# Start of a fused embedding, cross-network and MLP kernel: the first tile placed by TensorE, later steps for the next tile's pairs

### Which function is being tuned?

```python
e = jnp.stack([tbl_0[ids[:, 0]], ..., tbl_38[ids[:, 38]]], axis=1)      # (1024, 39, 16)
...
x0 = xk = e
for W in [f0, f1, f2]:           # (39*39, 128), (128*39, 128), (128*39, 128)
    z = jnp.einsum('bfd,bgd->bfgd', x0, xk).reshape(b, f * g, d)
    cur = jnp.einsum('bpd,pm->bmd', z, W)
    outs.append(cur)
    xk = cur
z = jnp.sum(jnp.concatenate(outs, axis=1), axis=-1)
h = jnp.concatenate([z, dense_ctx], axis=1)
h = jnp.maximum(h @ W_top1 + b_top1, 0.0)        # (400, 512)
h = jnp.maximum(h @ W_top2 + b_top2, 0.0)        # (512, 256)
return h @ W_top3                                # (1024, 1)
```

### What was edited?

- Tile 0 is gathered by field, with eleven transfers of 117 rows (three groups of samples) into `emb_first`. TensorE places the rows with a 0/1 matrix into a bank (`place_first`), and ScalarE copies the bank to `x_rep`; tile 0 isn't stored to DRAM. `shift_end` makes `x_end` in the same way.
- The indices of the other tiles, `ident` and the shift matrix are loaded behind `w1`; the shift matrix has 39 rows, and VectorE clears the other rows.
- The low part of `w1` is split in seven pieces: for the first 2,560 columns ScalarE copies the high part into five banks, and VectorE subtracts from there.
- The loads of `partners` come in two halves with semaphores of their own, the loads of `x_end` between them, and `x_diag` is cleared and loaded later.
- During tile 0 the pairs of tile 1 begin at step 8, not 3, each is summed 5 steps later, not 7, and `cur1` is copied at step 38, not 35.
- GpSimd issues nine of tile 2's ten gathers, adds the first block's parts, and then issues the tenth.

```diff
-WARM_UP = 14
+WARM_UP = 10
...
-S_PAIR = [3 + 4 * k for k in range(PAIRK)]
-S_HIGH = [x + 1 for x in S_PAIR]
-S_LOW = [x + 2 for x in S_PAIR]
-S_SUM = [x + 7 for x in S_PAIR]
-S_XBANK = 1
-S_XEND = S_PAIR[FULL - 1] + 2
+class Steps:
+
+
+    def __init__(self, begin, lag):
+        self.pair = [begin + 4 * k for k in range(PAIRK)]
+        self.high = [x + 1 for x in self.pair]
+        self.low = [x + 2 for x in self.pair]
+        self.sum = [x + lag for x in self.pair]
+        self.x_bank = begin - 2
+        self.x_end = self.pair[FULL - 1] + 2
+        self.cur1 = self.sum[-1] + 1
+
+
+LATE = PAIRK // 2
+S_USUAL, S_BEGIN = Steps(3, 7), Steps(8, 5)
 S_X = 17
+FIRST_OF_TWO = 9
...
+FIRST = -(-TILE_B // REP)
+FIRST_EARLY = 8
...
+        w1_banks = [x_bank, pairs, gx_bank, pieces[1], pieces[2]]
+        w1_steps = [(w1_raw[0][0], w1_raw[0][1], w1_loaded[0])] + [
+            (parts[1][:, a:b, :], slice((PARTS + a) * H, (PARTS + b) * H), w1_loaded[1])
+            for a, b in ((0, half // 2), (half // 2, half))]
+
...
-            sp.dma_start(ids[:], t["ids"]).then_inc(ids_loaded, 16)
-            sp.dma_start(first_row[:], t["first_row"]).then_inc(first_row_loaded, 16)
-            sp.dma_start(ident[:], t["ident"]).then_inc(const_loaded, 16)
-            sp.dma_start(take_low[:], t["take_low"]).then_inc(const_loaded, 16)
+            sp.dma_start(ids_first[:], t["ids_first"]).then_inc(ids_first_loaded, 16)
+            sp.dma_start(take_low[:], t["take_low"]).then_inc(take_low_loaded, 16)
             sp.dma_start(w0_raw, t["w0"].rearrange("(k p) m -> p k m", p=P)).then_inc(w0_loaded, 16)
             sp.dma_start(w0_swapped, t["w0_swapped"].rearrange("(k p) m -> p k m", p=P)).then_inc(w0_loaded, 16)
             for (part, cols), loaded in zip(w1_raw, w1_loaded):
                 sp.dma_start(part, t["w1"][cols, :].rearrange("(f g) m -> g f m", g=H)).then_inc(loaded, 16)
-            sp.dma_start(shift_rows, t["shift_rows"]).then_inc(const_loaded, 16)
+            sp.dma_start(place_rows[0:REP * F], t["place_rows"]).then_inc(place_loaded, 16)
+            sp.wait_ge(shift_cleared, 1)
+            sp.dma_start(shift_rows[0:F], t["shift_rows"]).then_inc(shift_loaded, 16)
+            sp.dma_start(ident[:], t["ident"]).then_inc(shift_loaded, 16)
+            sp.dma_start(ids[:], t["ids"]).then_inc(ids_loaded, 16)
+            sp.dma_start(first_row[:], t["first_row"]).then_inc(first_row_loaded, 16)
...
+            def load_end(tile, i):
...
+                first = x_wide[bass.ds(tile, 1), 0:F, :].rearrange("o r c -> (o r) c")
                 end = first[SPARE:SPARE + 1, :]
                 src = bass.AP(end.tensor, end.offset, [[0, END_SHIFTS], [COLS, END_FIELDS], [1, COLS]])
                 for r in range(REP):
                     sp.dma_start(x_end[i % 2][r * END:(r + 1) * END, :], src).then_inc(x_end_loaded[i % 2], 16)
-                sp.wait_ge(wide_stored, (tile + 1) * WIDE_STORES * 16)
-
-            def load_partners(tile, i):
...
+            def load_partners(tile, i, a, b, loaded):
+                if tile == 2 and a == 0:
                     sp.wait_ge(pairs_lo_ready, PAIRK)
+                sp.wait_ge(wide_stored, tile * WIDE_STORES * 16)
                 flat = x_wide[bass.ds(tile, 1), :, :]
...
+                    src = bass.AP(flat.tensor, flat.offset + (r + a * REP) * COLS,
+                                  [[COLS, F], [REP * COLS, b - a], [1, COLS]])
+                    sp.dma_start(partners[i % 2][r * F:(r + 1) * F, a:b, :], src).then_inc(loaded[i % 2], 16)
+                src = bass.AP(flat.tensor, flat.offset + (WHOLE_SHIFTS + a) * COLS,
+                              [[COLS, SPARE], [COLS, b - a], [1, COLS]])
+                sp.dma_start(partners[i % 2][REP * F:P, a:b, :], src).then_inc(loaded[i % 2], 16)
...
+            def load_late(tile, i):
+                load_end(tile, i)
+                load_partners(tile, i, LATE, FULL, partners_late)
...
-            store_tile(0, 0)
-            load_x(0, 0)
             store_tile(1, 1)
             load_x(1, 1)
             sp.wait_ge(w0_lo_ready, 1)
-            load_partners(1, 1)
-            sp.wait_ge(diag_cleared, 2)
-            load_diag(0, 0)
+            load_partners(1, 1, 0, LATE, partners_loaded)
+            load_late(1, 1)
...
-                        load_partners(tile + 2, (i + 2) % TILES)
+                        load_partners(tile + 2, (i + 2) % TILES, 0, LATE, partners_loaded)
+                        load_late(tile + 2, (i + 2) % TILES)
+                    if first and i == 0:
+                        sp.wait_ge(diag_cleared, 2)
+                        load_diag(0, 0)
...
+            def gather_first():
+
+                pool.wait_ge(ids_first_loaded, 16)
+                pool.tensor_tensor(rows_first[:], ids_first[:, 0, :], ids_first[:, 1, :], ALU.add).then_inc(rows_ready, 1)
+                pool.wait_ge(rows_ready, 1)
+                for j in range(FIRST):
+                    pool.indirect_dma_start(
+                        emb_first[:, j, :], None, t["table"],
+                        bass.IndirectOffsetOnAxis(ap=rows_first[:, j:j + 1], axis=0)
+                    ).then_inc(first_gathered[0 if j < FIRST_EARLY else 1], 16)
...
+            gather_first()
             pool.wait_ge(ids_loaded, 16)
             pool.wait_ge(first_row_loaded, 16)
-            for tile in range(2):
-                find_rows(tile, tile)
-                for j in range(GATHERS):
-                    gather(tile, tile, j)
-            for i in range(2):
-                pool.memset(x_diag[i][:], 0.0).then_inc(diag_cleared, 1)
+            find_rows(1, 1)
+            for j in range(GATHERS):
+                gather(1, 1, j)
             find_rows(2, 2)
-            for j in range(GATHERS):
+            for j in range(FIRST_OF_TWO):
                 gather(2, 2, j)
-            find_rows(3, 3)
...
             def quad(u, first, last):
...
                 for n in range(BLOCKS):
...
+                    if first and n == 0:
+                        add_parts(u, n)
+                        for j in range(FIRST_OF_TWO, GATHERS):
+                            gather(2, 2, j)
+                        find_rows(3, 3)
+                    if first and n in (1, 2):
+                        pool.memset(x_diag[n - 1][:], 0.0).then_inc(diag_cleared, 1)
...
-            for (part, cols), loaded in zip(w1_raw, w1_loaded):
+            for part, cols, loaded in w1_steps:
                 act.wait_ge(loaded, 16)
                 nc.scalar.activation(w1_hi[:, cols], part.rearrange("p f m -> p (f m)"), ACT.Copy
                                      ).then_inc(w1_hi_ready, 1)
+                if loaded is w1_loaded[0]:
+                    act.wait_ge(w1_hi_ready, 1)
+                    for c, dst in enumerate(w1_banks):
+                        nc.scalar.activation(dst[:], w1_hi[:, c * 512:(c + 1) * 512].bitcast(FP32), ACT.Copy
+                                             ).then_inc(w1_hi_banked, 1)
+            act.wait_ge(x_first_made, 1)
+            nc.scalar.activation(x_rep[0][:], x_first[:], ACT.Copy).then_inc(x_first_ready, 1)
             act.wait_ge(ones_set, TILES)
             copy_x_cols(0, 0)
             for k in range(PAIRK):
                 take_pairs_high(0, 0, k)
+                if k == 2:
+                    act.wait_ge(x_end_first_made, 1)
+                    nc.scalar.activation(x_end[0][:], x_end_first[0:LAST_ROWS, :], ACT.Copy
+                                         ).then_inc(x_end_first_ready, 1)
             copy_cur1_hi(0, 0)
...
+                    dve.wait_ge(partners_loaded[i % 2], (tile + i % 2) * 8 * PARTNER_LOADS)
+                if k == LATE:
+                    dve.wait_ge(partners_late[i % 2], (tile + i % 2) * 8 * LATE_LOADS)
...
+            nc.vector.memset(start_rows[:, 0:(PAIRK + 1) * P], 0.0).then_inc(shift_cleared, 1)
             dve.wait_ge(w0_loaded, 2 * 16)
             nc.vector.tensor_tensor(w0_raw, w0_raw, w0_swapped, ALU.add).then_inc(w0_summed, 1)
-            dve.wait_ge(const_loaded, 3 * 16)
+            dve.wait_ge(take_low_loaded, 16)
             dve.wait_ge(w0_hi_ready, 1)
...
-            for n, (part, cols) in enumerate(w1_raw):
+            for c, hi in enumerate(w1_banks):
+                dve.wait_ge(w1_hi_banked, c + 1)
+                last = nc.vector.tensor_tensor(w1_lo[:, c * 512:(c + 1) * 512],
+                                               w1_raw[0][0].rearrange("p f m -> p (f m)")[:, c * 512:(c + 1) * 512],
+                                               hi[:], ALU.subtract)
+            last.then_inc(w1_lo_ready, 1)
+            for n, (part, cols, _) in list(enumerate(w1_steps))[1:]:
...
-                    pe.wait_ge(x_rep_loaded[0], 16 * X_LOADS)
+                    pe.wait_ge(x_first_ready, 1)
...
+            def place_first(early):
+
+                pe.wait_ge(first_gathered[early], 16 * (FIRST_EARLY if early == 0 else FIRST - FIRST_EARLY))
```

(101 more changed lines are left out.)

30 lines of the change are left out of this document (13 added, 17 removed).

### What did one profiled run look like?

The page is one execution under the profiler, slowest core; times in us unless marked ns, Lnnn a source line. Parts: engine busy times, 40 slices in busy tenths (PEclk is TensorE's granted clock), DMA queues, the critical chain, the costliest instruction groups (busy, mean ns, idle before and its releaser), DMA issues.

```text
span 1277.6 us, 21969 instructions
## 1 busy us (share of the span) xinstructions
PE 1242.5 (97%) x5909; PEld 1009.5 (79%) x5909; DVE 1054.5 (83%) x3210; ACT 951.9 (75%) x3112; POOL 957.4 (75%) x745
## 2 busy tenths in 40 slices
PE   3699999999999999999999999999999999999998
PEld 2477788888788887888878888788878888788887
DVE  3499999788987899788897798978899788987884
ACT  2388888678876788777886788867888678877773
POOL 7588888678886888867886778877888678884552
PEclk9899999999999999999999999999999999999999
DMA  6573333322333332323333133332233332333000
GB/s 155 106 208 84 80 82 83 81 55 52 71 76 82 80 70 54 65 64 83 81 75 69 33 76 83 83 80 43 51 77 83 80 74 51 59 76 74 3 2 1
DMA packets 137182, 92.02 MB, mean 72 GB/s; under 512 B 92355, under 2 KB 100035, under 8 KB 136718
## 3 DMA queue, kind: packets, MB, share of 16 engines
q1 hardware_dynamic: 126819, 87.99, 29.9%
q0 software_dynamic: 10240, 2.64, 2.6%
HBM read 84.08 MB, written 3.87 MB: 69 GB/s over the span
## 4 chain that ended last, share of the span: by engine, by line
PE 93%; DVE 2%; POOL 2%; issue 1%; DMA 1%; SPq 1%; ACT 0%; DVEq 0%; ACTq 0%; POOLq 0%
PE pieces L783 23%; PE pieces L785 22%; PE pieces L784 22%; PE cur_bank L809 6%; PE gx_bank L797 5%; PE cur_bank L767 4%; PE cur_bank L765 3%; PE cur_bank L766 3%; POOL emb L372 2%; DVE parts L599 1%; PE cur_bank L835 1%; PE gx_bank L737 1%; DMA partners<-x_wide 1%; PE cur_bank L819 1%; PE cur_bank L820 0%
## 5 line engine op out<-in xcount | busy, mean ns | idle before, releaser
L443 ACT ACTIVATE parts<-pieces,x_cols 128x128 f32<-128x128 f32 x2560 | 728.0, 373 | 236.4 <-PE pieces L785 174.6
L599 DVE SCALAR_TENSOR_TENSOR parts<-pieces,x_cols,parts 128x128 f32<-128x128 f32 x2432 | 685.6, 345 | 177.1 <-PE pieces L785 126.0
L783 PE MATMUL pieces<-w_hi,cur_hi 128*128 128x512 f32 (+1 forms) x1280 | 543.5, 425 | 10.0 <-issue 7.1
L784 PE MATMUL pieces<-w_lo,cur_hi 128*128 128x512 f32 (+1 forms) x1280 | 498.9, 390 | 0.0
L785 PE MATMUL pieces<-w_hi,cur_lo 128*128 128x512 f32 (+1 forms) x1280 | 498.9, 390 | 0.0
L381 POOL TENSOR_TENSOR parts<-parts 128x1024 f32<-128x1024 f32 x127 | 304.8, 2400 | 185.8 <-DVE parts L599 181.8
L372 POOL DMA_INDIRECT emb<-in_table,rows x320 | 312.0, 975 | 81.9 <-issue 67.9
L783 PEld LDWEIGHTS pieces<-w_hi,cur_hi 128*128 128x128 f32 x1280 | 241.9, 189 | 69.4 <-issue 11.5
L785 PEld LDWEIGHTS pieces<-w_hi,cur_lo 128*128 128x128 f32 x1280 | 241.2, 188 | 51.6
L784 PEld LDWEIGHTS pieces<-w_lo,cur_hi 128*128 128x128 f32 x1280 | 242.1, 189 | 50.2
L386 POOL TENSOR_TENSOR tails<-parts 128x512 f32<-128x512 f32 x127 | 164.3, 1294 | 18.1
(11 more groups left out here) (90 smaller groups left out, 634.5 us busy)
## 6 DMA issues: line engine op xcount, KB each, us to landing
partners<-x_wide SPq DMA_DIRECT2D x93, 468.0 KB
x_end<-x_wide SPq DMA_DIRECT2D x96, 80.0 KB
x_rep<-x_wide SPq DMA_DIRECT2D x96, 78.0 KB
partners<-x_wide SPq DMA_DIRECT2D x93, 80.0 KB
emb<-in_table,rows POOLq DMA_INDIRECT x320
x_diag<-x_cols SPq DMA_DIRECT2D x256, 10.0 KB
partners<-x_wide SPq DMA_DIRECT2D x31, 132.0 KB
x_wide<-emb SPq DMA_DIRECT2D x32, 80.0 KB
```

The source lines that it names most:

```text
L443: last = nc.scalar.activation(parts[n % 2][:, 4 * i + r, :], src[:, r * H:(r + 1) * H], ACT.Copy, scale=x_cols[n // 4][:, n % 4, f:f + 1])
L599: nc.vector.scalar_tensor_tensor(acc, src[:, r * H:(r + 1) * H], x_cols[n // 4][:, n % 4, f:f + 1], acc, ALU.mult, ALU.add).then_inc(acc_d ...
L783: nc.tensor.matmul(dst[:, 0:width], hi[:, cols], w1_hi[:, ws], start=True, stop=False)
L784: nc.tensor.matmul(dst[:, 0:width], hi[:, cols], w1_lo[:, ws], start=False, stop=False)
```

### How long did it take before?

| what | before |
|---|---|
| time, median of 3 runs | 1279.15 us (1278.62 to 1280.03) |
| time of the profiled execution | 1279.35 us |
| its span | 1277.6 us |
| TensorE (PE) busy | 1242.5 us, 97% |
| VectorE (DVE) busy | 1054.5 us, 83% |
| GpSimd (POOL) busy | 957.4 us, 75% |
| ScalarE (ACT) busy | 951.9 us, 75% |

### Did it help?

The edit hardly moved the run time (-0.42%).

| what | before | after |
|---|---|---|
| time, median | 1279.69 us (1278.62 to 1280.25, 6 runs) | 1274.22 us (1273.63 to 1274.57, 6 runs) |
| ratio to before | | 0.9958 (95%: 0.9945 to 0.9970) |
| span of the profiled execution | 1277.6 us | 1272.3 us |
| TensorE busy | 1242.5 us | 1245.4 us |

The change made the kernel faster by 5.5 us (1279.69 - 1274.22), a bit over half of the 9.7 us that were forecast, and the time lies 0.2 us above the range.

The account below looks back on a forecast made before the run. TensorE, busy nearly without a gap from the second tile on, was taken as the bound, so time saved at the start comes off one for one: 1279.15 - 2.8 (start) - 6.9 (tile 0's steps) = 1269.5 us, range 1265.5 to 1274.

Parts of the forecast that it names:

- The stall in tile 0 is a wait for partners that land late: Tile 0's steps: tile 1's pairs stand at step 3, their partners land only at 53.05 us; TensorE idles some 8 us.
- 1 to 2 us of wait and no fall of the clock there: Tile 0, pairs at step 8 and half the partners enough to start: the wait left, with TensorE's clock staying whole.
- The second layer starts 2.8 us earlier: Start of the kernel, without the store to DRAM and load back: second layer near 38.3 us instead of 41.10.
- until about 21.5 us: Start: shifting waits for ScalarE's high part of w1, five bank copies, the rest of w1 and the x_rep copy.
- The late copy of cur1 makes a new gap of about 2 us: End of tile 0: cur1 copied at step 38 of 40 leaves little cover before tile 1, costing about 2 us.
- 2.8 us from the start and 6.9 us from tile 0's steps: Whole kernel: both gains taken off 1279.15 us, giving 1269.5 us; tile 0's steps were put at net some 7 us.
- 8 and 3.4 us that go: Tile 0's steps: some 8 us of TensorE idle time, and 3.4 us from running at 1.2 GHz until past 60 us.
- The way to the other side: Tile 1's gathers wait for indices behind w1, partners land later, TensorE stalls and halves its clock: about 1281 us; slower 3%.

### Why the direction was right and the size was not

**The main cause of the gain.** In the kernel before, VectorE, in its fixed order, cannot go on in tile 0 until the partners of tile 1's first pair have landed; that pair started at 56.06 us, and TensorE idled some 8 us and then ran at 0.50 of its clock until past 60 us. Loading the partners in two halves, with the pairs waiting for the first only, ends this: on the kernel before, with only the loads of x_end moved between the halves beside it, it gives 1267.40 us (ratio 0.9900, 0.9884 to 0.9917), 12.9 us less. With the partners loaded whole in the changed kernel, 1279.66 us are left (1.0002, 0.9992 to 1.0011), no gain at all; there VectorE waited 5.86 us right ahead of the pair, and TensorE idled 5.21 us. One thing in the stall of before stays open: its longest idle time of TensorE, 6.09 us, ended with VectorE's work on step 3, which stands ahead of the pair and started at 52.44 us though its matmuls had ended at 44.1 us. The Trainium skill says why half a load can be used only with a count of its own: by "DMA: Bandwidth & Descriptors", section "Why a DMA increments its semaphore by 16 and not by 1", only the full count says that all data landed. No run here waits for a part of one count; with a count for each half the first pair starts at 44.96 us, and at 56.06 us with one count for the whole.

**The measured 5.5 us** are this gain less what the rest of the change costs: 7.4 us when each time is set against the kernel before on its own chip (12.9 - 5.5), 6.8 us by the medians alone (1274.22 - 1267.40). The runs do not split this cost into a clean sum, but they show three parts of it. The sizes are rough, as the ratios' intervals overlap in each of the three, though the executions lie apart. The later steps, added to the halves alone, cost 2.9 us (1270.25 us). The indices behind the weights cost 1.6 us (1273.06 against 1271.48 us, both with the usual steps). The clearing of x_diag and its loads, put back early in the changed kernel, gave 1.9 us (1272.32 us against 1274.22).

Point by point:

- *The stall in tile 0 is a wait for partners that land late; with the pairs at step 8 and half of the partners enough, 1 to 2 us of wait and no fall of the clock there.* Right in the main (step 3's late start, above, was not in it): VectorE's first pair started at 48.09 us, TensorE did not idle at it, and the clock stayed at 1.00 from 54 to 60 us. But the cure was credited to the halves and the later steps together. With the usual steps in the changed kernel TensorE did idle 3.25 us for the pair, and the clock fell, and still the time was 1273.06 us: the later steps took that idle time away and cost as much at the end of the tile. With the indices loaded first again and the usual steps they are not needed: the pair then started at 45.11 us without a wait.
- *The second layer starts 2.8 us earlier.* This step failed: it started at 40.96 us, 0.14 us earlier. The forecast waited for ScalarE (until about 21.5 us), but in TensorE's queue eight warm-up matmuls and the second placing of tile 0's rows stood in front, so that x_rep was copied only at 23.31 us. The first shift was 0.91 us earlier than before (24.15 against 25.06 us), and one more shift left 0.13 us of that at the first sum over pairs (31.18 against 31.31). And most of the 2.8 us would not have counted: without those eight warm-ups the second layer started at 38.75 us, 2.2 us earlier, and the kernel took 1273.91 us. VectorE's first pair started at 47.94 us, where it had been 48.09, since the partners had not moved; TensorE idled 1.56 us for it, and tile 1 began only 0.15 us earlier (78.82 against 78.97). The forecast added two gains that lie on parallel paths to the same pair.
- *The late copy of cur1 makes a new gap of about 2 us.* The mechanism was right, its size off: the gap was 3.78 us, with another of 1.12 us at 67.8 us, and the clock fell to 1.2 GHz after it, for which nothing was set down. The late copy alone gives 2.12 us (the later steps on the halves alone). The rest is two small additions of VectorE that stand ahead of cur1's low part: put behind it, the gap is 1.92 us and the time 1271.32 us. They took 0.92 and 1.24 us, where 0.43 and 0.29 us are their length with GpSimd at other work. GpSimd was adding at the same time (1.28 us from 74.66 and 1.26 us from 76.09 us), since by the second block it was 4.65 us later with its additions than in the run with the halves alone: three gathers and a clearing of x_diag stood before them. By the Trainium skill ("GPSIMD Engine Reference", section "Specifications") GpSimd's way to SBUF is shared with VectorE where VectorE has two SBUF inputs, as these additions have; the traces agree.
- *Sum: 2.8 us from the start and 6.9 us from tile 0's steps.* The start gave 0.14 us. The forecast's own terms for tile 0's steps (8 and 3.4 us that go, less 1 to 2 us of wait and about 2 us of gap) come to 7.4 to 8.4 us and not to 6.9. Tile 0's steps took 38.0 us (40.96 to 78.97) instead of 44.5 (41.10 to 85.57), 6.5 us less: the gaps were 4.9 us (3.78 + 1.12) and not 2, so 11.4 us (6.5 + 4.9) went, as reckoned, and the wait at the first pair did not come. Of the 6.6 us at tile 1's start (85.57 - 78.97) 5.3 us are in the span. Tile 1, with the halved clock, took back 0.4 us (36.34 against 35.95 us). The other 0.9 us went in small parts over the later tiles (the lead was 6.2 us at tile 2 and 5.3 us at the last). With the halves alone the lead was 12.6 us at tile 2 and 12.8 us at the last tile, so something else in the change costs this; the runs do not show what.
- *The way to the other side: tile 1's gathers wait for indices behind the weights.* They did: they started at 21.05 us instead of 16.99. It made the gain smaller and did not turn it into a loss, as step 8 is reached only at about 48 us, when the half has just landed.

### What carries over to other kernels?

Where an engine in fixed order waits for a large load of which it first needs a part, split the load and its count before anything else is moved: here that gave 12.9 us, and the schedule built around it gave about 7 us back. Find every path that ends at the same wait before adding up gains; a start 2.2 us earlier changed the time by nothing that these runs resolve while the partners landed when they did. Work that is moved "off the path" of an engine (a clearing, the last gather) can come back when that engine then runs late and its additions fall together with another engine's.

### What did the runs show of the hardware that was not expected?

- In the trace of before, and in no other here, ScalarE and VectorE started steps 2 to 4 of tile 0 up to 9.2 us after their matmuls had ended (their idle times of 7.54 and 7.99 us are put down to "remote" and "issue"), while the loads of partners were under way. It does not come back with the x_diag transfers in their old place, nor with whole loads in the changed kernel; the two together, as before had them, were not tried there. Its cause stays open, and so does whether it delayed the landing itself, which with whole loads in the changed kernel came about 3 us earlier (53.13 against 56.06 us).
- VectorE's additions of 128x256 and 128x128 took 0.41 to 0.43 and 0.27 to 0.29 us by themselves. Beside GpSimd's additions they took up to 1.32 and 1.27 us in the changed kernel, and up to 1.44 us (128x256, the usual steps) over all traces.
- The clock fell after shorter idle times than the 6.09 us of before, and their length alone does not tell when: after 2.12 us without a matmul in the run with the later steps on the halves alone, the granted clock was below 1.00 as follows (stretches of that run).

```profile
72.00:75.00 3.00, 1.24 (x7) 0.79 (x5) 2.97 (x11) 1.89 (x7) 2.23 (x4) 1.00 0.33 106
75.00:77.00 2.00, 1.63 (x4) 1.38 (x5) 0.86 (x2) 0.00 (x0) 1.90 (x3) 0.57 0.96 243
77.00:79.00 2.00, 2.00 (x6) 1.58 (x6) 0.63 (x3) 1.63 (x5) 1.92 (x2) 0.58 1.03 288
```

It fell too after 1.92 us (VectorE's additions behind cur1), but an idle time of 1.56 us (the run without the eight warm-ups) was followed by 1.00, and so was one of 3.02 us, ahead of tile 1 in the run with the partners loaded whole:

```profile
84.48 0.47 PE L890 MATMUL pieces<-w_hi,cur_hi 128*128 128x512 f32 x1 [3.02 <-issue]
84.00:90.00 6.00, 5.52 (x24) 4.52 (x25) 4.27 (x14) 4.34 (x15) 5.52 (x5) 1.00 0.56 136
```

By the Trainium skill, "TensorE: Matmul & The Clock Gate", section "What's actually happening", the engine has 1.2 GHz when idle and 2.4 GHz when busy; the two levels agree with the rows, 0.43 us for 512 columns after the gap and 0.23 us elsewhere.
